# A language-model tower: finer waits around the batches, row maxima ahead of the scores, and a prologue laid out by stages

### Which function is being tuned?

```
# 8 x 1024 token ids, 256 features
h = embed[hash(ids)] @ proj_w.T * scale               # 64 -> 256
xn = layernorm(h)
# attention: 16 heads, 16 features each (8 plain, 8 rotated), causal, T = 1024
q_c, q_e, k_c, k_e, v = (xn @ W*_down) per head @ W*_up_*
q, k = concat(q_c, rope(q_e)), concat(k_c, rope(k_e))
h = h + (softmax(mask(q @ k.T / 4)) @ v) @ Wc
x2 = layernorm(h)
# feed forward: 8 experts, best 2 by softmax(x2 @ gate), capacity 2560 rows each, and a shared one
y = sum over the two experts of weight * down_e(silu(gate_e(x2)) * up_e(x2))
out = h + y + down_s(silu(gate_s(x2)) * up_s(x2))
```

### What does the change do?

The embedding and the input norm get semaphores of their own (`e_pe`, `e_act`, `n_dve`, `n_act`), no longer part of the `f_` ones; lines in which only such a name changed are left out below. The order of the first part becomes: embeddings of batches 0 and 1, norm of batch 0, projections of 0, projections of 1, maxima of units 0 and 1. Batch 1's embedding is written to `x2` in place of `hx`, and its norm is put between the VectorE and ScalarE steps of the projections of batch 0. The loads of units 0 to 2 are issued between the stores of the projections of batch 1. The norms that had no unit beside them (batches 0 and 1 of the input, batch 7 before the router) are applied by VectorE in place of GpSimd; those beside units stay on GpSimd. Waits of PE on whole stages become waits by bank or by half, in units, projections, `back` and the shared runs. In units 0 and 2 of a batch the two maxima blocks of the first step go before the scores. The eight statistics of `back` follow all four additions. In the first product group of the projections the two products with the low half of `x` go last.

```diff
@@ -429,12 +429,14 @@
-        f_pe = Steps(sem("front_pe"), ["et0", "et1", "h0", "h1", "h2", "h3", "x0", "x1", "x2", "x3"] + qk
+        e_pe, e_act = (Steps(sem(f"embed_{n}"), ["et0", "et1", "h0", "h1", "h2", "h3"]) for n in ("pe", "act"))
+        f_pe = Steps(sem("front_pe"), ["x0", "x1", "x2", "x3"] + qk
                      + [f"v{k}" for k in range(4)])
-        f_act = Steps(sem("front_act"), ["et0", "et1", "h0", "h1", "h2", "h3", "ln", "rs", "xh0", "xh1", "xh2", "xh3"]
+        f_act = Steps(sem("front_act"), ["xh0", "xh1", "xh2", "xh3"]
                       + behind("hc", "he", "mc", "me") + ["v0", "he3", "v1", "me3", "v2", "v3"])
         norm_steps = [f"ag{t}" for t in range(TILES)] + ["var", "n1", "n2", "n3", "n4"]
-        f_dve = Steps(sem("front_dve"), [f"st{t}" for t in range(TILES)] + norm_steps + ["xl0", "xl1", "xl2", "xl3"]
+        n_dve, n_act = Steps(sem("input_norm"), [f"st{t}" for t in range(TILES)] + norm_steps), Steps(sem("input_root"), ["ln", "rs"])
+        f_dve = Steps(sem("front_dve"), ["xl0", "xl1", "xl2", "xl3"]
                       + behind("rc", "re", "t1", "t2") + ["re3"])
@@ -465,7 +467,7 @@
         b_dve = Steps(sem("back_dve"), [f"{a}{t}" for t in range(TILES) for a in ("rc", "y")] + ["zl0", "zl1", "zl2", "zl3"]
-                      + [f"{a}{x}" for k in range(4) for a, x in (("a", k), ("st", 2 * k), ("st", 2 * k + 1))]
+                      + [f"a{k}" for k in range(4)] + [f"st{t}" for t in range(TILES)]
                       + norm_steps + ["p1", "p3", "gate"])
@@ -475,6 +477,9 @@
+        def input_of(b):
+            return x2 if isinstance(b, int) and b == 1 else hx
+
         def norm_beside(b, q, left):
@@ -491,12 +496,11 @@
             front1(0)
-            norm(f_dve, f_act, 0, hx, hx)
+            front1(1)
+            norm(n_dve, n_act, 0, hx, hx)
             front2(0)
-            front1(1)
-            norm(f_dve, f_act, 1, hx, hx)
+            front2(1)
             maxima()
-            front2(1)
@@ -536,8 +540,10 @@
             def front1(b):
-                alone(sp, f_act.sem, f_act.by("h3", b), waited_sp)
-                sp.dma_start(rows("h", b), hx[:]).then_inc(h_stored.sem, 16)
+                alone(sp, e_act.sem, e_act.by("h3", b), waited_sp)
+                if isinstance(b, int) and b == 1:
+                    sp.wait_ge(h_stored.sem, h_stored.by(0))
+                sp.dma_start(rows("h", b), input_of(b)[:]).then_inc(h_stored.sem, 16)
@@ -551,6 +557,8 @@
                 for s in range(4):
+                    if b == 1 and s < 3:
+                        load_aug(0, s)
                     store(s, 0)
@@ -579,8 +587,6 @@
             def maxima():
-                for q in range(3):
-                    load_aug(0, q)
                 move_max(0, 0)
@@ -651,28 +657,30 @@
-                if isinstance(b, int) and b < 2:
-                    pe.wait_ge(f_act.sem, f_act.by("h3", b))
-                else:
-                    pe.wait_ge(b_dve.sem, b_dve.by("a3", b - 2))
+                if at_first(b):
+                    pe.wait_ge(e_act.sem, e_act.by("h3", 1))
+                elif isinstance(b, int) and b == 1:
+                    pe.wait_ge(f_act.sem, f_act.end(0))
                 for n in range(4):
                     half, ct = divmod(n, KT)
+                    if b >= 2:
+                        pe.wait_ge(b_dve.sem, b_dve.by(f"a{n}", b - 2))
                     for x in range(4):
...
                         pe.wait_ge(f_norm.sem, f_norm.by(f"xn{t}", b))
-                        ins = pe.transpose(st[:, n, P * x:P * (x + 1)], hx[:, t, P * ct:P * (ct + 1)], identf[:])
+                        ins = pe.transpose(st[:, n, P * x:P * (x + 1)], input_of(b)[:, t, P * ct:P * (ct + 1)], identf[:])
                     ins.then_inc(f_pe.sem, 1)
@@ -680,11 +688,13 @@
                         if n < 4:
-                            pe.wait_ge(f_dve.sem, f_dve.by(f"xl{max(n, 1)}", b))
+                            pe.wait_ge(f_dve.sem, f_dve.by(f"xl{n}", b))
+                            pe.wait_ge(f_act.sem, f_act.by("xh1", b))
                         else:
...
                         products(pe, st[:, n % 4, :], lambda ct: [w[:, ct, side, k] for w in keep["w_qk"]],
-                                 lambda ct: [x[:, ct, BANK * c:BANK * (c + 1)] for x in (xn_h, xn_l)], KT).then_inc(f_pe.sem, 1)
+                                 lambda ct: [x[:, ct, BANK * c:BANK * (c + 1)] for x in (xn_h, xn_l)], KT,
+                                 None if n else (f_dve.sem, f_dve.by("xl1", b))).then_inc(f_pe.sem, 1)
                 for k in range(4):
@@ -731,22 +741,21 @@
                 pe.wait_ge(m_loaded.sem, m_loaded.by(u))
-                if q == 0:
-                    pe.wait_ge(v_moved.sem, v_moved.end(b))
-
-                    if left >= UB:
-                        pe.wait_ge(f_act.sem, f_act.by("v1", b + 1))
-                    else:
-                        pe.wait_ge(b_dve.sem, b_dve.by("a3", b - 1))
                 if at_first(u):
                     pe.wait_ge(ones_loaded, 16 * UB)
-                if q == 2:
-
-                    if left >= UB + 2:
-                        pe.wait_ge(f_act.sem, f_act.by("h3", b + 2))
-                    if not at_first(b):
-                        pe.wait_ge(b_act.sem, b_act.end(b - 1))
-                        pe.wait_ge(b_dve.sem, b_dve.end(b - 1))
+
+                def banks_free(p):
+                    if q == 0:
+                        if left >= UB:
+                            pe.wait_ge(f_act.sem, f_act.by(f"v{1 + 2 * p}", b + 1))
+                        else:
+                            pe.wait_ge(b_dve.sem, b_dve.by("a3", b - 1))
+                    if q == 2:
+                        if left >= UB + 2:
+                            pe.wait_ge(e_act.sem, e_act.by("h3", b + 2))
+                        if not at_first(b):
+                            pe.wait_ge(b_act.sem, b_act.end(b - 1))
+                            pe.wait_ge(b_dve.sem, b_dve.by(("p3", "gate")[p], b - 1))
@@ -780,9 +789,13 @@
                     blocks = [k for k in range(MAX_FROM[s], MAX_FROM[s + 1]) if left >= 2]
+                    ahead = s == 0 and q % 2 == 0
+                    if ahead:
+                        for k in blocks[0:2]:
+                            max_block(u + 2, (q + 2) % UB, k)
                     for p in range(2):
-                        if p and s == 0 and q == 0 and left >= UB:
-                            pe.wait_ge(f_act.sem, f_act.by("v3", b + 1))
+                        if s == 0:
+                            banks_free(p)
                         scores(s, p)
@@ -792,8 +805,10 @@
                                 max_turn(u + 1)
-                        for k in blocks[p:p + 1]:
+                        for k in blocks[p:p + 1] if not ahead else ():
                             max_block(u + 2, (q + 2) % UB, k)
+                    if s == 0 and q == 0:
+                        pe.wait_ge(v_moved.sem, v_moved.end(b))
                     if s:
@@ -804,9 +819,10 @@
             def back(b, more):
-                pe.wait_ge(a_out.sem, a_out.before(UB * b + UB))
                 pe.wait_ge(a_exp.sem, a_exp.before(UB * b + UB))
                 for t in range(TILES):
+                    if t % 4 == 0:
+                        pe.wait_ge(a_out.sem, a_out.by(str(t // 4), UB * b + UB - 1))
                     if t >= 4:
@@ -863,21 +879,21 @@
             act.wait_ge(first_loaded, 16 * 3)
-            for steps in (f_act, a_exp, a_out, b_act):
+            for steps in (e_act, n_act, f_act, a_exp, a_out, b_act):
                 act.sem_inc(steps.sem, steps.free)
...
                 for k, bank in enumerate((2, 3, 0, 1)):
-                    act.wait_ge(f_pe.sem, f_pe.by(f"h{k}", b))
-                    a(hx[:, 2 * k:2 * k + 2, :].rearrange("p t c -> p (t c)"), st[:, bank, :], ACT.Identity,
-                      scale=scale[:, 0:1]).then_inc(f_act.sem, 1)
+                    act.wait_ge(e_pe.sem, e_pe.by(f"h{k}", b))
+                    a(input_of(b)[:, 2 * k:2 * k + 2, :].rearrange("p t c -> p (t c)"), st[:, bank, :], ACT.Identity,
+                      scale=scale[:, 0:1]).then_inc(e_act.sem, 1)
@@ -920,6 +936,8 @@
                         mid_e()
+                    if at_first(b) and s == 2:
+                        rsqrt(n_dve, n_act, 1)
                 act.wait_ge(v_moved.sem, v_moved.before(b))
@@ -1018,17 +1036,13 @@
-            def norm(steps, act_steps, run, src, out):
-                norm_place(steps, run)
-                norm_apply(steps, src, out, range(TILES))
-
             rows_of(1)
@@ -1141,15 +1155,27 @@
-            def norm_input(steps, run):
-                dve.wait_ge(f_act.sem, f_act.by("h3", run))
+            def norm_input(run):
+                for k in range(4):
+                    dve.wait_ge(e_act.sem, e_act.by(f"h{k}", run))
+                    norm_stats(n_dve, run, input_of(run), (2 * k, 2 * k + 1))
+
```

(95 more changed lines are left out.)

### What does the profiler show before the change?

The page is one execution under the profiler, slowest core; times in us unless marked ns, Lnnn a source line. Parts: engine busy times, 40 slices in busy tenths (PEclk is TensorE's granted clock), DMA queues, the critical chain, the costliest instruction groups (busy, mean ns, idle before and its releaser), DMA issues. The chain is left out here.

```text
span 2250.1 us, 34854 instructions
## 1 busy us (share of the span) xinstructions
PE 2047.0 (91%) x13321; PEld 1324.0 (59%) x13321; DVE 1426.8 (63%) x2866; ACT 1059.5 (47%) x1556; POOL 835.9 (37%) x1102
## 2 busy tenths in 40 slices
PE   5679999999999999999999999976999999989997
PEld 4525445545546436436446444435788888878886
DVE  3376786787686786786876877523355555545454
ACT  1405656665665664674764764652144444422120
POOL 3414234445446436436436314354100001017543
PEclk9859999999999999999999999996999999999998
DMA  5354545544525334244253343115343333337755
GB/s 192 100 80 123 119 117 147 145 135 128 113 57 139 95 71 143 68 99 136 59 115 120 70 96 86 52 63 207 114 139 127 127 127 127 113 111 235 243 186 180
DMA packets 177058, 275.78 MB, mean 123 GB/s; under 512 B 21916, under 2 KB 144284, under 8 KB 170652
## 3 DMA queue, kind: packets, MB, share of 16 engines
q1 hardware_dynamic: 162556, 237.89, 38.8%
q0 software_dynamic: 14336, 35.67, 5.0%
HBM read 138.39 MB, written 135.00 MB: 122 GB/s over the span
## 5 line engine op out<-in xcount | busy, mean ns | idle before, releaser
L1196 DVE TENSOR_REDUCE mx<-sm 128x1 f32<-128x512 f32 (+3 forms) x1216 | 745.3, 656 | 159.4 <-PE sm L712 151.7
L963 ACT ACTIVATE prob<-st 128x1024 f32<-128x1024 f32 (+3 forms) x768 | 593.0, 810 | 317.8 <-PE st L758 311.4
L712 PE MATMUL sm<-ka,qa 96*128 96x128 bf16 (+3 forms) x2304 | 448.6, 286 | 30.2 <-DMA ka<-qk_parts 17.0
L1068 POOL TENSOR_SCALAR_AFFINE_SELECT prob<-prob 128x256 f32<-128x256 f32 x512 | 207.0, 407 | 617.5 <-ACT prob L963 612.7
L758 PE MATMUL st<-qa,ka 99*128 99x512 bf16 (+3 forms) x1536 | 387.1, 335 | 34.7 <-ACT prob L963 16.4
L712 PEld LDWEIGHTS sm<-ka,qa 96*128 96x128 bf16 x2304 | 191.4, 100 | 334.0 <-DVE mx L1196 208.9
L773 PE MATMUL pv<-prob,v 128*32 128x512 f32 (+3 forms) x3072 | 330.7, 504 | 3.2 <-POOL prob L1068 2.7
L758 PEld LDWEIGHTS st<-qa,ka 99*128 99x128 bf16 x1536 | 130.6, 100 | 195.8 <-ACT prob L963 66.5
L1589 POOL DMA_INDIRECT room<-expert_out,gather_idx x128 | 124.7, 974 | 192.5 <-DMA expert_out<-eo 95.1
L1712 ACT ACTIVATE sil<-gu 128x512 f32<-128x512 f32 x64 | 38.3, 598 | 226.4 <-PE gu L1342 226.4
L1789 DVE TENSOR_TENSOR e_sil<-e_sil,gu 128x512 f32<-128x512 f32 x80 | 54.9, 686 | 132.4 <-ACT e_sil L1725 132.4
(11 more groups left out here) (213 smaller groups left out, 3670.4 us busy)
## 6 DMA issues: line engine op xcount, KB each, us to landing
qk_parts<-parts SPq DMA_DIRECT2D x64, 384.0 KB, 2.6
ka<-qk_parts SPq DMA_DIRECT2D x192, 128.0 KB, 7.9
queues<-zero SPq DMA_DIRECT2D x32, 640.0 KB, 7.0
xg<-queues SPq DMA_DIRECT2D x40, 512.0 KB, 4.3
expert_out<-eo SPq DMA_DIRECT2D x40, 512.0 KB, 2.9
qa<-qk_parts SPq DMA_DIRECT2D x32, 384.0 KB, 4.9
h_rows<-hx SPq DMA_DIRECT2D x8, 1024.0 KB, 4.5
qa<-qk_parts SPq DMA_DIRECT2D x32, 256.0 KB, 5.7
```

The lines of the kernel that those rows point to most:

```text
L712: ins = pe.matmul(sm[:, max_bank(k), w * x:w * (x + 1)], qa[0:AUG, slot, hh, P * i:P * (i + 1)], ka[0:AUG, slot, hh, k0:k0 + w], start=par ...
L963: a(prob[:, n % 4, :, off:BANK], st[:, 2 * p:2 * p + 2, off:BANK], ACT.Exp).then_inc(a_exp.sem, 1)
L1068: nc.gpsimd.affine_select(out=at, in_=at, compare_op=ALU.is_ge, fill=0.0, base=0, pattern=[[0, 2], [1, P]], channel_multiplier=-1).then_in ...
L1196: nc.vector.tensor_reduce(mx[:, heads[0]:heads[-1] + 1, i, part], sm[:, max_bank(k), 0:w * len(heads)].rearrange("p (h k) -> p h k", k=w), ...
```

### How fast was the old version?

| what | us |
|---|---|
| measured, median of 3 | 2254.03 |
| profiled execution | 2251.83 |
| its span | 2250.1 |
| PE busy in the span | 2047.0 (91%) |
| VectorE (DVE) busy | 1426.8 (63%) |
| ScalarE (ACT) busy | 1059.5 (47%) |
| GpSimd (POOL) busy | 835.9 (37%) |
| embedding of batch 0, first PE work of `towers` | starts at 43.23 |
| projections of batch 0, first product | starts at 72.69 |
| embedding of batch 1, first PE work | starts at 99.40 |
| row maxima of units 0 and 1, first PE work | starts at 123.16 |
| projections of batch 1, first product | starts at 174.97 |
| maxima of unit 2, beside the first scores | the first reduction starts at 198.96 |

### What did the forecast say?

PE was taken to set the time nearly everywhere, about 95% busy from 300 us on. Savings of 19 + 7 + 4 + 5 + 11 = 46 us gave 2208 us, range 2194 to 2228 us.

### Faster or slower?

The edit saved 0.72% of the run time.

The changed kernel takes 2237.15 us (median of four runs, 2235.79 to 2238.76) against 2254.61 us for the kernel before beside it: the ratio is 0.9928, 95% interval 0.9916 to 0.9941. It is 17.5 us faster, where 46 were forecast. The profiled execution's span went from 2250.1 to 2234.1 us, 16.0 us less.

A forecast was written before the change was run, and what follows sets the result against it.

The forecast's parts named there:

- Batches: Units and stages between them: PE's waits for low half (7.6 us) and value banks (6.8 us) partly filled, 11 us saved.
- Maxima ahead of the scores: Some 14 units: maxima put first delay the first exponentials by 1.5 us or more each, and the clock falls.
- the strongest way to the other side: Slower kernel: loads hold back batch 1's stores, VectorE work stretches batch 0, maxima delay exponentials; 2260 us, chance of slower 0.02.
- First part: Start to first maxima: nearly all of 23.8 us goes by reordering, less perhaps 4 us for added VectorE steps; net 19 us.
- The prediction's own case for a slower kernel: First part's share: loads in SyncE's queue hold back batch 1's stores, eating the gain; whole case 2260 us, chance of slower 0.02.
- Last norm and shared runs: Between last attention and experts: last norm 7 us, wait for shared weights 4, waits between shared runs 5 saved.
- The last norm: Ahead of the router: PE waits 17.9 us; with VectorE applying the norm about 7 us go.
- the start of the shared products: PE's wait of 10.7 us for the shared weights hides routing, splitting and loads that stay, so only 4 us go.
- The waits between shared runs: PE's waits between runs of the shared products, 5.3 us, all go.

### Why was the prediction right in direction and wrong in size?

**The outcome and its main cause.** The change made the kernel 17.5 us faster (2254.6 to 2237.2 us, ratio 0.9928), outside the range of 2194 to 2228 us that was given for it. What won is mostly one part of it: norms without a unit beside them are applied by VectorE in 2.67 us in place of 9.64 on GpSimd. That brought the end of the first norm 7 us forward in the first part (12.6 us saved in all) and the products behind the last norm, ahead of the router, 6.5 us. What ate most of the missing 28.5 us is another part: the eight statistics of the output stage behind all four additions. With that order alone put back the kernel took 2217.1 us, 20 us less; with the first maxima blocks behind the scores as well it took 2213.1 us, inside the range.

**Batches: forecast 11 us faster, measured 13.4 slower. This step failed.** The prediction said that waits of PE for the low half of the normed input (7.6 us in six) and for the value banks (6.8 us) would be partly filled. It priced what PE waited for and not what stands ahead of it in VectorE's order. The additions free PE's banks earlier, but all eight statistics (2.71 us) now lie between the last addition and the low halves, where one pair (0.75 us) had been: the low halves start 4.7 us behind the last addition in place of 2.7. So PE waited 3.7 us where it had waited 1.3, 21.6 us in all; 0.8 us of each of these is a wait that the transposes ahead of it had before. The granted clock of the six stages was 0.92 to 0.96, where it had been 1.00. The six stages went from 236.6 to 255.9 us; with the statistics back they took 234.9, half of the difference idle time (10.4 us) and half busy time of PE for the same instructions (10.5 us), part of which ran at the lower level of 1.2 GHz. The kernel before with late statistics alone took 2261.5 us, 8 us more. The Trainium skill (TensorE: Matmul & The Clock Gate, Part 1, What's actually happening) calls the throttled clock the default, which activity releases; the rows agree in that products started 0.43 us apart behind the wait (granted clock 0.51) and 0.23 us apart a few products later (1.00).

The size of 11 us was not far off, but not by the path given. With the statistics and the maxima blocks both in their old places, the batches took 10.9 us less than in the kernel before, while the two named waits were not filled: they had grown from 7.6 to 10.3 us and from 6.8 to 10.4. What had gone are other waits of PE, for ScalarE's `big` and VectorE's additions and logits: 12.8 us before, 1.0 us then. That the number comes so close is luck.

**Maxima ahead of the scores: named only as a risk, and real.** The prediction named, as the strongest way to the other side, first exponentials 1.5 us or more later in each of some 14 units with a falling clock, as part of a slower kernel. (Its own terms for that case, 20 us lost against 16 kept, give 2258 us and not the 2260 that it states.) With the blocks behind the scores again the kernel took 2227.1 us, 10 us less; on top of the restored statistics it was 4 us (2213.1 against 2217.1). Moved ahead, the blocks fill a wait of 0.44 us and are then missing in the next, which grows from 0.93 to 1.29 us, and sums behind it take 1.94 us in place of 1.06. The idle time there is about the same, and what costs is the clock. With the statistics in their old place, the granted clock of the first 10 us of a batch's units was 0.83 in all six batches that follow such a stage while the blocks stood ahead, and 1.00 in five of the six with the blocks behind. With the late statistics the clock fell there in two of six against one of six, so most of the 7.7 us that the units gained in that comparison (4.6 of them PE's busy time) came from stretches further on. Why the second gain shrinks beside the first isn't settled. The two times of 2217.1 and 2213.1 us have intervals that overlap, and stretches of units differ in steps that go with the clock: one and the same unit sequence took 131.3, 133.0 or 134.2 us at a clock of 0.99, 0.97 or 0.96.

**First part: forecast 19 us, measured 12.6, and for another reason. This step failed too.** The prediction credited the new order of stages with nearly all of the 23.8 us from the embedding of batch 1 to the first maxima, 17.0 of them idle PE, and called the faster norm of batch 0 cancelled by the second embedding. With the old order put back and VectorE kept for the norms the kernel took 2235.0 us, no slower, and the first part ended at 186.3 us against 185.4. So the gain there does not need the order. Of the 11.7 us that the first part gained with the old order, 7.3 are the end of the first norm (64.3 us in place of 71.7). The faster norm of batch 1 adds nothing there: the maxima wait for loads in both kernels, PE standing idle for 17.0 and 16.9 us. For the remaining 4.4 us the trace has PE at a granted clock of 0.72 from 60 to 70 us and 1.00 from 70 to 80, where it had been 0.50 and 0.66, and the products of the second embedding take 3.7 us in place of 5.4. No run took this apart from the engine of the norm or from PE's finer waits.

The new order does remove the idle time, and gives it back in three places, against the old order with the same engines: the first transposes start at 67.9 us in place of 62.2, since the second embedding delays the norm (5.7 us, foreseen); the projections of batch 0, with the norm of batch 1 among VectorE's work, take 33.1 us in place of 28.3 (4.8, foreseen as 4); and the projections of batch 1 take 35.4 us in place of about 25. The last is the mis-sized term: it was taken as nothing. There the loads of units 0 to 2 share the DMA engines with the stores, a store lands in 8.5 us in place of 2.6, and ScalarE waits 12.3 us for stores before it may write their buffer again. The Trainium skill (DMA: Bandwidth & Descriptors, Issuing engines are not separate DMA queues) says that DMAs started by the scalar, sync or gpsimd engine run on the same 16 DMA engines and interleave with each other; the rows agree in that a store among the loads landed in 8.5 us, with 0.90 of the 16 engines' time taken in that stage, and in 2.6 us without them. With the loads behind the stores the stage took 27.4 us and a store 2.6, but the maxima then waited 15.1 us, and the kernel took 2244.4 us. The prediction's own case for a slower kernel had named this mechanism, though not in the sum.

**Last norm and shared runs: forecast 16 us, measured 16.8; the total holds, the parts do not, which is luck.** The last norm gave 6.5 (7 forecast) and the start of the shared products 3.7 (4). The waits between shared runs, taken at 5.3, gave under 2, since 3.8 us came back as a wait for another product of VectorE. What made up for it is 2.7 us in the router's products (6.97 to 4.26 us, at a granted clock of 0.84 in place of 0.50), and 1.5 us at the start of the routed items.

### What carries over to other kernels?

Before work is moved "out of the way" on a helper engine, write down that engine's order up to what the bottleneck waits for next: here a buffer came free 0.8 us earlier, and the next operand 2.0 us later. Price a wait of TensorE by what it does to the clock behind it as well; here that doubled it. And when a reordering hides an idle stretch, check what fills the DMA engines and the other queues in the new overlap: a hidden wait of 17 us came back in full, and the old order with the faster engine for the norms was as good. A wait is worth filling only if the filler is not needed in a longer wait behind it.

### What did the runs show that was not expected?

- An fp32 subtract and multiply by per-partition values over 128x256 takes 0.33 us on VectorE (2.67 for eight) and 1.21 on GpSimd (9.64 for eight), 3.6 times as long.
- PE's clock in the six stages between batches was 1.00 with a longest idle stretch of 1.3 or 1.8 us ahead of the products, 1.00 in four of six with 3.2 us, and 0.92 to 0.96 in all six with 3.7 us. The length of one idle stretch does not settle it: at the start of a batch's units the clock fell in six of six batches with no wait longer than 1.3 us, and in one of six with that wait cut into 0.44 and 0.93 us.
- Gains from two orders that act in different stages, 20 and 10 us alone, gave 24 together and not 30; the runs of the two kernels that differ by the second order spread by 2 and 8 us.
